# Front of an attention and gated layer: the flag, the statistics, the bias parts and TensorE's fillers rearranged; ends of the gated layer reordered

## The chip, the core and the metric

One core of one Trainium2 chip. The metric is the device time of one execution in microseconds (us), the median of several runs. TensorE does the matmuls, VectorE, ScalarE and POOL (GpSimd) the elementwise work, SyncE issues most transfers between HBM and the on-chip memories.

## The reference

x is 2048 rows of 256 numbers. Attention and gated layer both read the normalised rows, and both results are added to x.

```python
xn = layernorm(x)
q, k, v = xn @ Wq + bq, xn @ Wk + bk, xn @ Wv + bv      # 16 query heads, 4 key heads, 16 wide
q_hat, k_hat = q / (norm(q) + 1e-6), k / (norm(k) + 1e-6)
q_r, k_r = rope(q_hat * alpha * sqrt(16)), rope(k_hat)
attn = softmax(where(causal, q_r @ k_r.T / sqrt(16), -inf))
y = (attn @ v) @ Wo + bo
gate, up = split(xn @ ternary(w_gate_up).T)             # 1024 hidden each
h = silu(gate) * up
out = x + y + (h * rsqrt(mean(h * h) + eps)) @ ternary(w_proj).T
```

## The kernel before, in words

The rows lie in 16 blocks of 128, four blocks make a chunk (`NCH` = 4 chunks, `BPC` = 4 blocks). Each engine has its own program; the order is written out by hand, and semaphores join the engines. An operation wrapped in `link` also waits for its own end before the next one of that engine.

**Front.** SyncE loads x in four chunks, with the projection weights behind the first and the rope tables behind the second. ScalarE issues alpha's load, broadcast to 128 partitions, and the three bias loads. VectorE (`guard_scales`) takes the largest |alpha|, sets `bigf` if it is above a bound, and works out scales; TensorE and VectorE read the flag and branch: the usual branch uses no row maxima. VectorE's `statistics(b0, b1)` works out mean and reciprocal root (`rsqrt`, three Newton steps) of each row, in three sets: blocks 0 to 3, 4 to 7, 8 to 15; each set ends with an increment of `rstd_ready`. The normalised blocks `xn` are made by VectorE (0 and 1), ScalarE (2 to 7: `normal`) and POOL (8 to 15). POOL first splits the biases into three bf16 parts (six operations, L458 to L463, `bias_ready`), then alpha's scales and shifts. TensorE turns pairs of blocks (`x_turn`, L1078), multiplies them with the weights (`qkv_block`, L1084) and adds the biases by a matmul (`qkv_bias`, L1087); ScalarE copies the results, for the first eight blocks with their squares (`square`, L572). TensorE's `keep_warm` (L1096) issues transposes of the identity whose result nobody reads: `WARM` = 22 at the start, 6 after the fourth block. ScalarE's order per pair is: copies of the turned rows, square and copy of two blocks, then two normals; the squares of blocks 2 and 3 stand behind the normals of blocks 4 and 5.

VectorE then does for chunk 0 the sums of squares (L720), norms and scaling (`rope_a`), rotation (`rope_b`) and the split into parts (`rope_c`). TensorE turns these parts in five units ("T", L1108 and L1112), VectorE and ScalarE copy them out of PSUM (`turn_out`). Scores, unit transposes and other short results share three PSUM slots, taken in the order of the plan; a slot's next user waits for the engine that empties it.

**Attention.** `attention_plan` lists the steps: "S" scores of a key block against 512 queries (L1212), ScalarE's exponential (L632), POOL's causal mask (L508), "V" the product with the values (L1233), two steps behind. "T" units of chunk 1 are spread by `TURN_IN_0` into the last steps of chunk 0; the rest stand behind its last "V". When a group of four heads is done, its accumulator is copied to `yraw`, by ScalarE in chunk 0 (`LASTV0`), by VectorE in later chunks (L1010), and SyncE's two transfers bring numerator and denominator to `ynum` and `yden`; `normalise` divides (L865, L866), and the out projection (L1144) follows.

**Gated layer.** 32 tiles (4 chunks, 8 hidden tiles of 128): `gate_up(n)` (L1283, eight matmuls), ScalarE's silu (L646), VectorE's product (L1042) to `hbuf`, its high part by ScalarE (L652) and low part by VectorE (L1047), ScalarE's square (L655), POOL's running sum of squares `ssum` (L534, L537), and `down` five tiles later (L1299). `gate_up(n)` waits for the product of tile n - 2. The last chunk's normalisation of its second half stands at tiles 2 and 3, in two pieces of 256 columns, ahead of that tile's product; its out projection at tile 4. At a chunk's end TensorE sums `ssum` over the partitions (`sum_squares`, L1266), VectorE works out the reciprocal root (`inverse_rms`) and adds the scaled result to x (`final`, L922), block by block. SyncE writes chunks 0 to 2 whole and the last chunk in four transfers (L426).

## Time and profile before

| | us |
|---|---|
| median of 3 runs (424.65 to 425.61) | 425.49 |
| the profiled execution | 423.58 |
| its span, first to last instruction | 421.8 |
| TensorE matmul busy | 375.6 (89%) |
| ScalarE busy | 336.9 (80%) |
| VectorE busy | 278.3 (66%) |
| POOL busy | 140.6 (33%) |
| chain that ended last, by engine | PE 39%, ACT 32%, issue 13%, DVE 10%, POOL 3% |

In the rows further down PE is TensorE's matmuls, PEld its weight loads, DVE VectorE, ACT ScalarE, SP SyncE. L12 is line 12 of the kernel before. In brackets stands how long the engine had idled, and what ended the wait. Times within the execution are counted from the span's start.

### The profile page before, as it was taken

The numbers are of one execution on the slowest core, as the hardware profiler recorded it, in microseconds if no ns is written. First come the engines' busy times: TensorE is split into PE (matmuls) and PEld (weight loads), VectorE is DVE, ScalarE is ACT, GpSimd is POOL, SyncE is SP. The second block draws the span as 40 slices with busy tenths as digits, with TensorE's granted clock in tenths as the row PEclk, the third lists the DMA queues.
The fourth block names the chain that finished last, engine by engine and source line by source line (L and its number), as shares of the span: only waits on it lengthen the run. The fifth ranks groups of instructions, "written<-read, shape, count | busy, mean of one in ns | idle before, by whom it ended". The sixth has DMA issues, their size and how long they took to land.

```text
span 421.8 us, 7397 instructions
## 1 busy us (share of the span) xinstructions
PE 375.6 (89%) x2814; PEld 149.9 (36%) x2814; DVE 278.3 (66%) x585; ACT 336.9 (80%) x432; POOL 140.6 (33%) x195
## 2 busy tenths in 40 slices
PE   4696888799999999898999899899899899999993
PEld 4364424124322331211214211212133556665662
DVE  4999896997341349996040999995522957666673
ACT  1286798997799989999998999999997565666560
POOL 5740276143122041223310610502002454645561
PEclk9699999999999999999999999999999999999998
DMA  5600002000182000128000102020000000101011
GB/s 152 174 2 0 1 31 73 2 0 2 49 141 63 0 2 26 51 51 172 4 27 0 51 25 76 27 75 2 26 2 26 0 2 1 52 1 51 0 52 54
DMA packets 27945, 16.26 MB, mean 39 GB/s; under 512 B 18559, under 2 KB 25346, under 8 KB 27906
## 3 DMA queue, kind: packets, MB, share of 16 engines
q1 hardware_dynamic: 27744, 15.73, 13.8%
q8 instruction: 24, 0.39, 0.4%
q14 instruction: 15, 0.12, 0.1%
q10 hardware_dynamic: 162, 0.01, 0.0%
HBM read 6.30 MB, written 2.10 MB: 20 GB/s over the span
## 4 chain that ended last, share of the span: by engine, by line
PE 39%; ACT 32%; issue 13%; DVE 10%; POOL 3%; DMA 1%; POOLq 0%; DVEq 0%; ACTq 0%
ACT probs L632 31%; PE pp L1283 12%; PE pp L1233 8%; PE pp L1299 5%; PE pp L1212 5%; PE pp L1144 4%; POOL probs L508 3%; PE pp L1084 2%; DVE stats L682 1%; DMA alpha<-in_L_attn_alpha_dram 1%; PE pp L1112 1%; DVE nva L673 1%; DVE nvb L674 1%; PE pp L1266 1%; PE pp L1253 1%
## 5 line engine op out<-in xcount | busy, mean ns | idle before, releaser
L632 ACT ACTIVATE probs<-pp 128x1024 f32<-128x1024 f32 x272 | 252.4, 1150 | 11.5 <-PE pp L1212 11.5
L1233 PE MATMUL pp<-probs,vst 128*32 128x512 f32 (+3 forms) x1280 | 146.3, 539 | 8.4 <-POOL probs L508 8.3
L508 POOL TENSOR_SCALAR_AFFINE_SELECT probs<-probs 128x256 f32<-128x256 f32 (+1 forms) x112 | 56.7, 524 | 216.4 <-ACT probs L632 213.8
L1212 PE MATMUL pp<-stacks 64*128 64x512 f16 (+3 forms) x640 | 97.9, 351 | 15.0 <-ACT probs L632 5.6
L1212 PEld LDWEIGHTS pp<-stacks 64*128 64x128 f16 x640 | 24.9, 93 | 137.3 <-ACT probs L632 117.6
L537 POOL TENSOR_TENSOR probs<-probs 128x512 f32<-128x512 f32 x28 | 42.7, 1526 | 35.7 <-ACT probs L655 35.5
L1283 PE MATMUL pp<-xh,qkv 128*128 128x512 f16 x128 | 48.5, 379 | 1.4 <-DVE probs L1042 1.4
L1283 PE MATMUL pp<-xl,qkv 128*128 128x512 f16 x128 | 48.5, 379 | 0.0
L1233 PEld LDWEIGHTS pp<-probs,vst 128*32 128x32 f32 x1280 | 26.9, 108 | 54.3 <-issue 37.5
L646 ACT ACTIVATE probs<-pp 128x512 f32<-128x512 f32 x32 | 19.1, 597 | 30.7 <-PE pp L1283 30.5
L1042 DVE TENSOR_TENSOR probs<-probs,pp 128x512 f32<-128x512 f32 x32 | 21.9, 684 | 20.3 <-ACT probs L646 17.4
L1010 DVE COPY yraw<-pp 128x512 f32<-128x512 f32 x12 | 8.3, 688 | 37.6 <-PE pp L1233 37.6
L1299 PE MATMUL pp<-qkv,stacks 128*128 128x256 bf16 x256 | 32.5, 273 | 0.0
L865 DVE RECIPROCAL yden<-yden 128x512 f32<-128x512 f32 (+1 forms) x9 | 26.9, 2990 | 7.6 <-DMA yden<-yraw 7.6
L1299 PEld LDWEIGHTS pp<-qkv,stacks 128*128 128x128 f16 x256 | 25.1, 98 | 8.6
L1084 PE MATMUL pp<-wqkv,xT 128*128 128x384 f32 x64 | 25.8, 531 | 0.5 <-ACT probs L632 0.5
L1047 DVE TENSOR_TENSOR stacks<-probs,stacks 128x512 f16<-128x512 f32 x32 | 24.8, 776 | 0.1
L976 DVE TENSOR_TENSOR x<-pp,x 128x512 f32<-128x512 f32 x6 | 4.1, 691 | 28.7 <-PE pp L1144 21.3
L652 ACT CAST stacks<-probs 128x512 f16<-128x512 f32 x32 | 19.6, 611 | 3.8 <-DVE probs L1042 3.8
L655 ACT ACTIVATE probs<-probs 128x512 f32<-128x512 f32 x32 | 20.2, 630 | 0.0
L1283 PEld LDWEIGHTS pp<-xh,qkv 128*128 128x128 bf16 x128 | 12.8, 100 | 14.2 <-DVE probs L1042 1.9
L1283 PEld LDWEIGHTS pp<-xl,qkv 128*128 128x128 bf16 x128 | 12.5, 98 | 12.0
(150 smaller groups left out, 375.7 us busy)
## 6 DMA issues: line engine op xcount, KB each, us to landing
x<-in_L_attn_x_dram SPq DMA_DIRECT2D x4, 512.0 KB, 5.8
w<-in_L_ffn_w_gate_up_dram SPq DMA_DIRECT2D x8, 256.0 KB, 2.7
ynum<-yraw SPq DMA_DIRECT2D x16, 128.0 KB, 2.7
yden<-yraw SPq DMA_DIRECT2D x16, 128.0 KB, 2.8
out_dram<-x SPq DMA_DIRECT2D x3, 512.0 KB, 3.2
w<-in_L_ffn_w_proj_dram SPq DMA_DIRECT2D x4, 256.0 KB, 2.7
out_dram<-x SPq DMA_DIRECT2D x4, 128.0 KB, 2.8
wqkv<-in_L_attn_Wq_dram SPq DMA_DIRECT2D x1, 256.0 KB, 4.9
```

Source lines behind the costliest of these rows:

```text
L508: nc.gpsimd.affine_select(out=d, in_=d, compare_op=ALU.is_ge, fill=0.0, base=0, pattern=[[0, d.shape[1]], [1, BLK]], channel_multiplier=-1 ...
L537: nc.gpsimd.tensor_tensor(ssum[:, c % 2, :], ssum[:, c % 2, :], sq[:, n % 2, :], ALU.add).then_inc(ssum_ready, 1)
L632: nc.scalar.activation(probs_v[:, n % PRING, 2 * p:2 * p + 2, :], pair(SLOT[("S", n, p)])[:, :, :], ACT.Exp, scale=exp_scale).then_inc(pro ...
L655: nc.scalar.activation(sq[:, m % 2, :], hbuf[:, m % 3, :], ACT.Square).then_inc(sq_ready, 1)
L865: link(nc.vector.reciprocal(den, den))
L1042: nc.vector.tensor_tensor(hbuf[:, n % 3, :], silu[:, n % 2, :], pp[:, 2 * (n % 2) + 1, :], ALU.mult).then_inc(h_ready, 1)
L1047: nc.vector.tensor_tensor(hparts[:, m % HR, 1, :], hbuf[:, m % 3, :], hparts[:, m % HR, 0, :], ALU.subtract).then_inc(lo_ready, 1)
L1084: mm(dst, xT[:, a, BLK * b:BLK * (b + 1)], wqkv[:, a, :], start=a == 0, stop=False)
L1212: ins = mm(pair(SLOT[u])[:, j, col:col + CH - q0], kst[rows, i, BLK * s:BLK * (s + 1)], qst[rows, c % 2, RATIO // 2 * i + p, q0:CH], start ...
L1233: ins = mm(acc(i)[32 * r:32 * r + 32, q0:CH], vst[:, s, i, :], probs_v[:, n % PRING, bank, col:col + CH - q0], start=s == 0, stop=n == LAS ...
L1283: ins = mm(pp[:, 2 * (n % 2) + half, :], wguT[:, a, F * half + 128 * ht:F * half + 128 * (ht + 1)], part[:, a, CH * c:CH * (c + 1)], start ...
L1299: ins = mm(pp[:, 4 + tb, 0:C], hparts[:, n % HR, k, BLK * tb:BLK * (tb + 1)], wpT[:, ht, :], start=ht == 0 and k == 0, stop=ht == NHT - 1 ...
```

## The change

- `large_flag`: ScalarE first loads alpha into one row (`arow`, 64 bytes), VectorE works the flag out of it on one partition; the broadcast load is issued second. `guard_scales` keeps the scales and moves behind the first statistics and VectorE's two normalised blocks.
- Statistics of blocks 4 to 15 are one set; `rstd_ready` has two steps in place of three. ScalarE's normals of blocks 4 to 7 and POOL's of 8 to 15 wait for the second.
- POOL waits for the first set before its six bias operations.
- `WARM` is 36, 24 and 12; the third stands ahead of the plan's first step, behind the last copy of the projected rows.
- Chunk 1's units are all copied by VectorE, one is turned a step earlier; the third and fourth accumulator of chunk 0 are copied by VectorE (`LASTV0` halved).
- The last chunk's second normalisation is in four pieces of 128 columns, at tiles 1, 2, 3 and 3, behind that tile's product and low part; the out projection waits for one piece per block.
- At the end POOL's sum of the last tile goes. TensorE adds that tile's squares by four more products, and does so one tile earlier in its order; the last two tiles' `down` are interleaved by block.
- The last four output transfers are issued by SyncE (blocks 12 and 14) and ScalarE (13 and 15).

```diff
-WARM = [22, 6]
+LAST_Y = {1: [0], 2: [1], 3: [2, 3]}
+WARM = [36, 24, 12]
-TURN_IN_0 = {11: 2}
+TURN_IN_0 = {10: 1, 11: 2}
...
-        BY_ACT = [("T", c, UNITS[j]) for c in (0, 1) for j in (1, 3)]
+        BY_ACT = [("T", 0, UNITS[j]) for j in (1, 3)]
...
-        LASTV0 = [LASTV[(0, i)] for i in range(RATIO)]
+        LASTV0 = [LASTV[(0, i)] for i in range(RATIO // 2)]
...
-            for b in range(BPC * (NCH - 1), NBLK):
+            for b in range(BPC * (NCH - 1), NBLK, 2):
...
             pool.wait_ge(bias_in, 16 * 3)
+            pool.wait_ge(rstd_ready, 1)
...
             pool.wait_ge(escale_ready, 1)
-            pool.wait_ge(rstd_ready, 1)
...
-            pool.wait_ge(rstd_ready, 3)
+            pool.wait_ge(rstd_ready, 2)
...
-            for n in range(NCH * NHT):
+            for n in range(NCH * NHT - 1):
...
+            act.dma_start(arow[0:1, :], alpha_d[None, :]).then_inc(arow_in, 16)
             act.dma_start(alpha[:, :], alpha_d[None, :].broadcast_to([128, HEADS])).then_inc(alpha_in, 16)
...
-                    if i >= 2:
-                        act.wait_ge(y_in[i % 2], 32)
...
+            for b in range(BPC * (NCH - 1) + 1, NBLK, 2):
+                act.wait_ge(final_ready, b + 1)
+                act.dma_start(out_v[:, b, :], x[:, b, :]).then_inc(out_done, 16)
...
+            def large_flag():
+
+                row, low = arow[0:1, :], amax[0:1, :]
+                link(nc.vector.scalar_tensor_tensor(out=row, in0=row, scalar=-1.0, in1=row, op0=ALU.mult, op1=ALU.min))
+                link(nc.vector.tensor_reduce(low, row, AX.X, ALU.min))
+                nc.vector.tensor_scalar(bigf[0:1, :], low, -BOUND_OK, None, ALU.is_lt).then_inc(big_ready, 1)
...
-                nc.vector.tensor_scalar(bigf[:, :], amax[:, :], -BOUND_OK, None, ALU.is_lt).then_inc(big_ready, 1)
...
-                    dve.wait_ge(down_done, BPC * (NHT * (c + 1) - 1) + tb + 1)
+                    dve.wait_ge(down_done, BPC * (NHT * (c + 1) - 1) + tb + 1 if c < NCH - 1 else BPC * (NHT * NCH - 2) + 2 * (tb + 1))
...
-            dve.wait_ge(alpha_in, 16)
-            guard_scales()
+            dve.wait_ge(arow_in, 16)
+            large_flag()
...
-                statistics(BPC, 2 * BPC)
-                statistics(2 * BPC, NBLK)
-                dve.wait_ge(rstd_ready, 3)
+                dve.wait_ge(alpha_in, 16)
+                guard_scales()
+                statistics(BPC, NBLK)
+                dve.wait_ge(rstd_ready, 2)
...
-                            if c:
+                            if p >= 2:
...
-                                if p == RATIO:
-                                    dve.wait_ge(acc_out, RATIO)
+                                if p == 2:
+                                    dve.wait_ge(acc_out, 2)
...
-                    if n in (2, 3):
-
-                        normalise(NCH - 1, 1, CH // 2 * (n - 2), CH // 2 * (n - 1))
...
+                    for k in LAST_Y.get(n, []):
+
+                        normalise(NCH - 1, 1, BLK * k, BLK * (k + 1))
...
-                    if c == NCH - 1 and tb == BPC // 2:
-                        pe.wait_ge(y_ready, 2 * (c + 1) + 1)
+                    if c == NCH - 1 and tb:
+                        pe.wait_ge(y_ready, 2 * (c + 1) + tb)
...
                 pe.wait_ge(qkv_ready, FIRST_Q)
+                keep_warm(WARM[2])
...
-                    pe.wait_ge(ssum_ready, NHT * (c + 1))
+
+                    last = c == NCH - 1
+                    pe.wait_ge(ssum_ready, NHT * (c + 1) - last)
+                    if last:
+                        pe.wait_ge(sq_ready, NCH * NHT)
...
+                        if last:
+                            ins = mm(pp[:, SS_BANK, tb:tb + 1], sq[:, (NCH * NHT - 1) % 2, cols], ones[:, :],
+                                     start=False, stop=True)
...
+                def down_last():
+
+                    for ready in (hi_ready, lo_ready):
+                        pe.wait_ge(ready, NCH * NHT)
+                    for tb in range(BPC):
+                        for n in range(NCH * NHT - 2, NCH * NHT):
+                            down_block(n, tb)
...
-                    if n == NCH * NHT + DLAG - 2:
+                    if n == NCH * NHT + DLAG - 3:
                         sum_squares(NCH - 1)
-                    if n >= DLAG:
+                    if DLAG <= n < NCH * NHT + DLAG - 2:
                         down(n - DLAG)
+                down_last()
```

## Rows read from the trace of the kernel before

**Rows 1.** Chain of waits, 0 to 60 us: start us, length us, engine, tile, line

```profile
0.80 4.62 DMA alpha<-in_L_attn_alpha_dram
...
9.35 0.18 DVE n L687
...
13.34 0.17 DVE nmr L689
...
21.88 0.65 DVE mv L685 x8
...
25.18 1.50 DVE n L720
...
28.62 0.52 DVE nvb L674
...
30.06 0.25 DVE nvb L674
...
40.77 1.86 PE pp L1108 x16
```

**Rows 2.** Timeline, 0 to 14 us: start us, length us, engine, line, operation, output and input

```profile
4.95 4.95 PE L1096 MATMUL pp<-identf 128*128 128x128 f32 x22 [4.95 <-POOL vst L451]
...
7.50 1.41 DVE L682 BATCH_NORM_STATS2 stats<-x 128x6 f32<-128x256 f32 x4 [0.85 <-DMA x<-in_L_attn_x_dram]
...
8.95 1.17 POOL L458 TENSOR_SCALAR brow<-bqkv 96x384 bf16<-96x384 f32 x1 [3.03 <-DMA bqkv<-in_L_attn_bv_dram]
```

**Rows 3.** Timeline, 30 to 50 us: the first scores

```profile
46.75 1.03 PE L1212 MATMUL pp<-stacks 64*128 64x512 f16 x8
```

**Rows 4.** Chain of waits, 325 to 352 us

```profile
327.72 1.68 DVE yden L865
...
330.41 0.69 DVE probs L1042
...
333.04 3.45 PE pp L1144 x16
```

**Rows 5.** Chain of waits, 380 to 423 us

```profile
409.13 1.64 POOL probs L537
...
412.49 1.07 PE pp L1266 x8
...
413.58 0.23 DVE n L913
```

**Rows 6.** SyncE's last four issues (L426), and one of them in the timeline

```profile
DMA to landing us min/median/max: 2.0/2.8/3.6
...
417.69 1.74 SPq L426 DMA_DIRECT2D out_dram<-x  x1
```

**Rows 7.** Timeline, 14 to 30 us, and ScalarE's alone, 20 to 27 us

```profile
14.85 0.91 POOL L463 TENSOR_TENSOR brow<-bqkv,brow 32x384 bf16<-32x384 f32 x1
...
16.26 4.81 PE L1084 MATMUL pp<-wqkv,xT 128*128 128x384 f32 x8
...
22.65 1.12 ACT L567 ACTIVATE probs<-x,nmr,rstd 128x256 f32<-128x256 f32 x2
22.69 1.45 PE L1084 MATMUL pp<-wqkv,xT 128*128 128x384 f32 x4
...
24.14 0.82 PE L1096 MATMUL pp<-identf 128*128 128x128 f32 x6
...
24.34 0.46 ACT L572 ACTIVATE rb<-pp 128x320 f32<-128x320 f32 x1
...
25.26 4.33 POOL L483 TENSOR_SCALAR probs<-x,rstd,nmr 128x256 f32<-128x256 f32 x8 [6.50 <-DVE nmr L689]
```

**Rows 8.** Busy time by stretch: stretch, length, engines (with instructions), granted clock, DMA

```profile
12.00:14.00 2.00, 0.00 (x0) 0.00 (x0) 1.75 (x8) 0.47 (x1) 1.83 (x3) 0.85 0.80 259
```

**Rows 9.** DMA issues at 0.8 us: transfer, queue, KB, us to landing

```profile
x<-in_L_attn_x_dram SPq DMA_DIRECT2D x1, 512.0 KB, 6.4
```

**Rows 10.** Timeline of TensorE, 60 to 73.5 us: the first scores of chunk 1

```profile
73.18 0.60 PE L1212 MATMUL pp<-stacks 64*128 64x512 f16 x4 [0.79 <-DVE stacks L332]
```

More of the change, by code:

```diff
@@ L134, in layer_kernel @@
         alpha = sb("alpha", [128, HEADS], f32)
+        arow = sb("arow", [128, HEADS], f32)
         cost = sb("cost", [128, NBLK, D], f32)
@@ L215, in layer_kernel @@
         x_in = [sem(f"x_in{c}") for c in range(NCH)]
-        alpha_in, wqkv_in, table_in = sem("alpha_in"), sem("wqkv_in"), sem("table_in")
+        arow_in, alpha_in, wqkv_in, table_in = sem("arow_in"), sem("alpha_in"), sem("wqkv_in"), sem("table_in")
         bo_in, wo_in, w_in = sem("bo_in"), sem("wo_in"), sem("w_in")
@@ L1189, in project_and_attend @@
                         if c < 2:
-                            pe.wait_ge(turned_out_act, 2 * (c + 1))
+                            pe.wait_ge(turned_out_act, 2)
                         else:
@@ L1262, in sum_squares @@
                 def sum_squares(c):
-                    pe.wait_ge(ssum_ready, NHT * (c + 1))
+                    last = c == NCH - 1
+                    pe.wait_ge(ssum_ready, NHT * (c + 1) - last)
+                    if last:
+                        pe.wait_ge(sq_ready, NCH * NHT)
                     for tb in range(BPC):
-                        ins = mm(pp[:, SS_BANK, tb:tb + 1], ssum[:, c % 2, BLK * tb:BLK * (tb + 1)], ones[:, :],
-                                 start=True, stop=True)
+                        cols = slice(BLK * tb, BLK * (tb + 1))
+                        ins = mm(pp[:, SS_BANK, tb:tb + 1], ssum[:, c % 2, cols], ones[:, :], start=True, stop=not last)
+                        if last:
+                            ins = mm(pp[:, SS_BANK, tb:tb + 1], sq[:, (NCH * NHT - 1) % 2, cols], ones[:, :],
+                                     start=False, stop=True)
                     ins.then_inc(ss_psum, 1)
@@ L1286, in gate_up, with down_block @@
                         ins.then_inc(done, 1)
+                def down_block(n, tb):
+                    ht = n % NHT
+                    for k in range(2):
+                        ins = mm(pp[:, 4 + tb, 0:C], hparts[:, n % HR, k, BLK * tb:BLK * (tb + 1)], wpT[:, ht, :],
+                                 start=ht == 0 and k == 0, stop=ht == NHT - 1 and k == 1)
+                    ins.then_inc(down_done, 1)
                 def down(n):
@@ L1297, in down @@
                     for tb in range(BPC):
-                        for k in range(2):
-                            ins = mm(pp[:, 4 + tb, 0:C], hparts[:, n % HR, k, BLK * tb:BLK * (tb + 1)], wpT[:, ht, :],
-                                     start=ht == 0 and k == 0, stop=ht == NHT - 1 and k == 1)
-                        ins.then_inc(down_done, 1)
+                        down_block(n, tb)
[4 more added lines that the diff above has]
+                        for n in range(NCH * NHT - 2, NCH * NHT):
+                            down_block(n, tb)
                 for n in range(NCH * NHT + DLAG):
```

## The prediction

> **What bounds the kernel now.** I read the chain of waits first, for three stretches: the front (0 to 50 us), the start of the gated layer (325 to 352) and the end (380 to 423). In the front the chain is VectorE almost alone. It waits for alpha's broadcast load, which lands at 5.42 (0.80 + 4.62), works on the scales until 6.65, branches, and starts the first chunk's statistics at 7.50; the small operations that turn them into a reciprocal root run from 9.35 to 13.51. The last set of statistics ends near 25.16, the row sums of the squares start at 25.18, the first transposes of the rotated rows at 40.77 and the first scores at 46.75 [rows 1, 2, 3]. From there to the gated layer ScalarE's exponentials and TensorE alternate, and no edit but one small group touches that stretch, so I let a gain in the front be carried through it unchanged. In the gated layer TensorE is the chain except where VectorE's reciprocals hold it. At the end the chain leaves TensorE for POOL's last sum, TensorE's column sums, VectorE's reciprocal root, the four final products and the last output transfers [rows 4 to 6].
>
> Then the timeline of these stretches, for what stands beside the chain. POOL's bias operations run from 8.95 to 15.76 [rows 2, 7], on top of VectorE's small operations: a set of 13 took 4.16 us (9.35 to 13.51), where the same 13 with POOL idle took 2.63 us (from 21.88 + 0.65 to 25.16) [rows 1]. The same is seen again where POOL normalises (25.26 to 29.59) [rows 7]: one step of the root on 80 columns costs 0.52 us inside that stretch and 0.25 after it [rows 1]. And TensorE's clock: it idles from 9.90 (4.95 + 4.95) until the first normalised pair, about 14.4, and its granted clock is down to 0.85 in the mean of 12 to 14 us [rows 2, 8]; the eight matmuls of the first two blocks then take 4.81 us, while four take 1.45 later [rows 7], that is 0.60 against 0.36 us each, the 1.2 and the 2.4 GHz level.
>
> **Front, part by part.**
> Flag from one row: the load in front of the chain is 64 bytes in place of 8 KB, so it lands ahead of 5.42. But the statistics need x as well, and x's first chunk lands 6.4 us after its issue at 0.80, at 7.20 [rows 9]. The start moves from 7.50 to about 7.25: 0.25 us, whatever the flag gains. What is late next is that load. The scales' 1.2 us (5.42 to 6.65) [rows 1, 2] less the flag's 0.15 is not saved, only moved behind the first two normalised blocks.
> POOL's biases behind the first statistics: that set falls from 4.16 to 2.6 us. With 0.25 it is ready at 13.51 - 0.25 - 1.56 = 11.7. The six bias operations took 6.8 us (8.95 to 15.76) [rows 2, 7], so they end at 11.75 + 6.8 = 18.6. TensorE waits for them in front of the first bias matmul.
> TensorE kept warm: 22 filler transposes took 4.95 us (0.225 each) [rows 2], six later ones 0.82 with the tail, 0.12 to 0.14 each [rows 7]. 36 last to 11.8 at the mixture and to 13.05 at the slow price; the first normalised pair is due at 11.7 + 0.9 = 12.6, so they cost between 0 and 0.4. The first two blocks then cost 2.9 in place of 4.81 and end near 16.7, which is early: the biases come at 18.6. So warm blocks earn nothing here by themselves; the bias matmul moves from about 20.6 to 18.6, and then ScalarE's squares and copies of two blocks end at 20.4.
> Later statistics in one set: VectorE does after 11.7: two normalised blocks 0.9, scales 1.1 to 1.8 beside POOL (1.5 taken, since the rows beside POOL are 1.6 times as long), statistics of 12 blocks 4.1 (1.41 for 4), their aggregates 0.9 (0.65 for 8) [rows 1, 2], one small set, 2.6 to 4.2. I take 3.1, as POOL is still at work on alpha's parts for two thirds of it. That ends at 22.2 (21.2 to 23.4), against 25.16: 3 us. But the order of ScalarE now matters. It normalises blocks 4 and 5 ahead of the squares of blocks 2 and 3, and the middle set used to release these normals before ScalarE came to them. From their start (22.65) to the end of the fourth square (24.34 + 0.46) are 2.15 us [rows 7]. Released at 22.2, the squares end at 24.35, and VectorE idles until then: the row sums start at 24.4 in place of 25.18, 0.8 us earlier. **That new wait takes most of what the set saves.**
> POOL's normals (4.33 us) then run from 22.2 to 26.5, while VectorE's steps on 80 columns begin at 25.9. Seven steps ran beside POOL before, at about 0.25 more each; one or two do now. That is 1.1 to 1.4 back, 1.1 taken. The rotated rows are ready 1.9 earlier.
> The Trainium skill, page "SBUF — State Buffer", section on the engine and DMA sides, says that a GpSimd operation and a VectorE operation with two SBUF inputs lock each other out of a shared port for a whole instruction; by the rows above the trace agrees, and the sum needs only the rows.
> Fillers 24 and 12: TensorE is in order, so 24 after the fourth block (done at about 22.1) last until 25.1 (0.12 each) or 25.4; the third pair of transposes stood at 24.8 before. ScalarE is the later one here (normals 6 and 7 until 25.7), so blocks 4 to 9 move by 0 to 0.5 only. They end at 37.0 in place of 37.4, the last copy at 37.5, and the 12 fillers at 39.0. The rotated rows' transposes start at 39.05 in place of 40.77, and at the upper level: 16 took 1.86 [rows 1], so the five units' 48 some 5.5, and the clock gives back 0 to 2.7 of the 5.98 us to the first scores. I take 0.4, since the units wait for VectorE's copies, which fill their slots in turn and are only 1.9 earlier themselves. The first scores are at 39.05 + 5.6 = 44.65 in place of 46.75. **Front: 2.1 us**, from 1.0 (late release, fillers at the slow price) to 2.8 (release at 21.2; then TensorE's queue decides).
>
> **Middle.** ScalarE gives two accumulator copies and two unit copies to VectorE, and one unit is turned a step earlier. The scores of chunk 1 start at 73.18 after VectorE's last unit copy [rows 10]. TensorE's work between 66.4 and that point is the same; VectorE has one copy more behind the last two units. I get 73.25: taken as 0, between 0.5 lost (both copies queue behind the last unit) and 0.5 gained.
>
> **Gated layer.** Two reciprocals of 256 columns (1.68 us) hold the product that TensorE waits for, and the out projection's 3.45 us end at 336.50 [rows 4]. Now the product goes first, and four pieces of 128 columns follow. Halving them costs between nothing (4.4 us in all, reciprocals and products) and 0.9 in fixed parts. With four products of 0.6 to 0.7 between them the last piece is ready at 334.5 to 335.4, and the projection's last quarter (0.86) ends at 335.4 to 336.3. TensorE fills its earlier gap but then waits for the pieces. **0.3 us**, from -0.3 (POOL beside the pieces) to 1.1.
>
> **End.** POOL's last sum goes: TensorE's column sums waited until 412.49; the sum before ends at 410.77 [rows 5]. They are 16 instead of 8 matmuls (1.07 each eight), so the root starts at 410.85 + 2.0 = 412.9 in place of 413.58. The last two tiles' products, in the new order, end at 415.6 with the fourth block, the first final product is due at 415.35 and takes its block from 414.3: hidden, and 0.3 is lost if it isn't. **0.65.** The outputs: four transfers by SyncE, whose third issue took 1.74 us, from 417.69, so the fourth went out at 419.5; landings are 2.0 to 3.6 us behind an issue [rows 6]. With two each on SyncE and ScalarE, the last issue follows the last product: 416.6 + 0.5 = 417.15, landing by 419.8 at 2.6. The last one landed about 421.45: 1.65 less, of which 0.65 is counted. **1.0**, from 0 (the long issue recurs on the last transfer) to 1.4.
> The Trainium skill, page "DMA: Bandwidth & Descriptors", section "Issuing engines are not separate DMA queues", says the same 16 engines carry all transfers and a second issuer saves only issue time, usually small. By that rule this term would be near 0; here the row shows an issue of 1.74 us, and that makes it the issuer's time that is saved.
>
> **Sum.** 2.1 + 0 + 0.3 + 0.65 + 1.0 = 4.05. Against the profiled execution (span 421.8, 423.58 in all, so 1.8 outside the span): 419.5. That execution is 1.9 below the median of the runs, 425.49; I take the gain from the median: 421.4.
>
> **The rivals.**
> Late release: guard, statistics and small set on VectorE are stretched by POOL so that blocks 4 and 5 are released at 24 or later; then the squares end as late as before and the front gives 0.2. Rows for it: the set beside POOL, 4.16 us. Against: only part of the work is small operations. Total 2.1, 423.4. Chance 0.12.
> The split of the outputs saves nothing, since 1.74 us is a property of the third transfer and not of its issuer: total 3.05, 422.4. Chance 0.17. It is the skill's rule of the paragraph above.
> The front is not led by VectorE alone and gives all of it: if the row sums start with the statistics at 22.2, 3.3 to 4 us; total 5.5, 420.0. Chance 0.10.
> Slower: TensorE now idles 2 us between its first two blocks (16.7) and the biases (18.6). If the granted clock falls there, blocks 2 and 3 cost 0.95 more each, 24 fillers 2.4 more, the remaining blocks start 4 us late and T starts near 45. The scores come 3.8 later than before; less the end's 1.95, the kernel is 1.9 slower, 427.4. It decides only if the clock falls in a gap shorter than the 3.5 us that stood before the fall in [rows 8]. Chance 0.05.
>
> **How the numbers follow.** The forecast has 0.56: 420.0 to 423.2 by its terms. The range takes in late release and the full gain: 419.2 to 424.2; the slower rival and half of the tails stay out. About 0.3% is what a measurement of this kernel tells from no change, 1.3 us. Faster by more than that (below 424.2): 0.89; within: 0.06; slower: 0.05.
>
> **What would show it.** First statistics at about 7.25, biases starting at 11.8 and ending near 18.6; ScalarE idle until the second set ends (22.2), row sums at 24.4 behind ScalarE's fourth square; clock 1.00 from 10 to 45 us; first scores at 44.65 relative to the span's start; out projection ending at 336.3 less the front's gain; POOL out of the last chain, no issue of over 1 us among the last four. It is wrong if the biases end after 20.2 (then they lead), if the clock dips, or if a stretch between 75 and 320 us changes its length by more than 0.5.

## The result, and the profile after

The changed kernel takes 421.28 us in the median of five runs (420.91 to 423.73), the kernel before 425.34 beside it: ratio 0.9926, interval 0.9904 to 0.9948, a gain of 0.7%. The same kernel in a second series (`after_again`, below) gives 0.9928, and its median is 3.05 us below that of before where the first is 4.1. The forecast was 421.4. Two runs far outside the rest, 893.62 us of `y_halves` and 444.42 us of the kernel before, were in a slow state of the chip and are left out of all medians and ratios.

| | before | after |
|---|---|---|
| profiled execution | 423.58 us | 421.28 us |
| its span | 421.8 | 419.5 |
| TensorE / ScalarE busy | 375.6 / 336.9 | 380.6 / 334.1 |
| VectorE / POOL busy | 278.3 / 140.6 | 277.5 / 138.7 |

The profiled executions lie 2.3 us apart, since that of before was one of its shorter ones. In the three series timed later, 25 of its 44 runs have a mean granted clock of 0.973 to 0.980 and take 424.85 to 426.20 us; the other 19, like the profiled one, have 0.984 to 0.989 and take 422.98 to 425.08. None of the 11 runs of the changed kernel is below 0.985. So some 1.8 us of the gain of 4.1 is in no stretch of the table below: it goes with a lower clock in most runs of before, and where in the execution that clock falls isn't known, as no such run was profiled. Cut at the same events, the two profiled spans differ so (us):

| stretch | before | after | gained |
|---|---|---|---|
| start to the first scores | 46.75 | 42.04 | 4.71 |
| to the first scores of chunk 1 | 26.43 | 26.79 | -0.36 |
| attention, to the first gated matmul | 249.52 | 250.00 | -0.48 |
| to the first gated matmul behind the out projection | 13.63 | 16.19 | -2.56 |
| to the last reciprocal root | 77.25 | 76.46 | 0.79 |
| to the first final product | 2.43 | 2.44 | -0.01 |
| to the end of the span | 5.79 | 5.58 | 0.21 |

So one stretch gave 4.71, and another took 2.56 of it back. The attention stretch scatters: over all profiles here it is 249.5 to 251.0 long, 250.92 in the second profile of the changed kernel itself. That is half of the scatter between single runs, and it is why the stretches below are compared by their own length. The front scatters less: the six kernels whose front is that of the changed kernel have their first scores at 42.04 to 42.62.

The front, timeline of the changed kernel, 0 to 14 us (start, length, engine, line, operation, output and input):

```profile
0.79 0.54 ACTq L545 DMA_DIRECT2D arow<-in_L_attn_alpha_dram  x1
...
1.36 0.39 ACTq L546 DMA_DIRECT2D alpha<-in_L_attn_alpha_dram  x1
...
2.01 0.17 DVE L700 SCALAR_TENSOR_TENSOR arow<-arow 1x16 f32<-1x16 f32 x1 [0.69 <-DMA arow<-in_L_attn_alpha_dram]
...
4.88 1.41 DVE L687 BATCH_NORM_STATS2 stats<-x 128x6 f32<-128x256 f32 x4 [2.34 <-DMA x<-in_L_attn_x_dram]
...
9.49 1.27 POOL L461 TENSOR_SCALAR brow<-bqkv 96x384 bf16<-96x384 f32 x1 [3.58 <-DVE nmr L694]
```

The flag is done at 2.5, and then VectorE idles until x's first chunk lands. That happens at 4.86 and not at 7.2 [rows 2, 9]: the statistics start 2.6 us earlier. The set of 13 small operations behind it now takes 2.5 us (6.74 to 9.28) where it took 4.16 [rows 1].

The same timeline, 14 to 26 us, and the first scores:

```profile
16.28 0.50 PE L1098 MATMUL pp<-brow,bsel 65*128 65x384 bf16 x2 [0.52 <-POOL brow L466]
...
19.39 0.17 DVE L694 SCALAR_TENSOR_TENSOR nmr<-mv,rstd 128x12 f32<-128x12 f32 x1
19.53 2.78 PE L1107 MATMUL pp<-identf 128*128 128x128 f32 x24
19.60 1.09 ACT L570 ACTIVATE probs<-x,nmr,rstd 128x256 f32<-128x256 f32 x2 [1.42 <-DVE nmr L694]
19.67 4.33 POOL L485 TENSOR_SCALAR probs<-x,rstd,nmr 128x256 f32<-128x256 f32 x8 [0.41 <-DVE nmr L694]
...
21.27 0.44 ACT L575 ACTIVATE rb<-pp 128x320 f32<-128x320 f32 x1
...
21.84 1.49 DVE L730 TENSOR_REDUCE n<-rb 128x80 f32<-128x1280 f32 x1 [2.28 <-ACT rb L575]
```
```profile
42.04 1.03 PE L1224 MATMUL pp<-stacks 64*128 64x512 f16 x8
```

Read it from the bottom: the row sums have waited 2.28 us for ScalarE's square, and ScalarE had itself waited for the joined set (`nmr`) with two normals ahead of its squares. It is the late release of the forecast. Ahead of the joined set the chain of waits leaves VectorE:

```profile
4.28 3.81 SPq L383
...
9.14 4.94 DMA x<-in_L_attn_x_dram
...
14.10 1.42 DVE stats L687 x4
```

SyncE needs 3.81 us to issue the second rope table, so x's last chunk is issued at 9.14 and lands at 14.08, and only then can VectorE start the last four blocks. In the changed kernel that costs almost nothing (VectorE would be ready at about 14.0, at 0.35 us a block from 11.20); in the profiles where this chunk lands later the first scores are later too, from 14.08 and 42.04 here to 14.36 and 42.40 in `y_halves` and 15.01 and 42.75 in `warm_old` (below). With the first chunk early, the last one is the next limit of the joined set.

The gated layer: chain of waits of the changed kernel, 318 to 340 us (start, length, what).

```profile
323.86 0.87 DVE yden L875
...
326.90 0.87 DVE yden L875
...
330.41 1.18 DVE ynum L876
...
331.64 3.54 PE pp L1155 x8
```

And its busy time by stretch (stretch, length, then PE, PEld, DVE, ACT, POOL with their instructions, granted clock, DMA share, GB/s):

```profile
10.00:14.00 4.00, 3.76 (x26) 3.12 (x25) 3.78 (x16) 2.13 (x5) 3.74 (x4) 1.00 0.99 293
...
34.00:40.00 6.00, 4.27 (x55) 3.57 (x54) 5.90 (x12) 3.15 (x5) 0.00 (x0) 1.00 0.00 0
...
330.00:332.00 2.00, 0.36 (x1) 0.36 (x2) 1.97 (x3) 0.10 (x1) 1.26 (x1) 0.85 0.00 0
332.00:334.00 2.00, 2.00 (x6) 1.55 (x6) 1.93 (x4) 0.00 (x0) 0.00 (x0) 0.50 0.00 0
334.00:336.00 2.00, 2.00 (x9) 1.21 (x8) 0.78 (x1) 0.00 (x0) 0.00 (x0) 0.80 0.00 0
```

Before, 16 matmuls of the out projection took 3.45 us [rows 4]; now 8 of them take 3.54. They come behind a gap of TensorE, and the granted clock is at its lower level (0.50, 1.2 GHz) while they run. In the front it is 1.00 throughout.

The end, timeline of the changed kernel, 409 to 420 us:

```profile
409.50 0.38 PE L1283 MATMUL pp<-ones,probs 128*128 128x1 f32 x2
...
411.48 0.22 DVE L923 TENSOR_SCALAR n<-pp,heps 128x4 f32<-128x4 f32 x1 [1.49 <-PE pp L1285]
...
413.92 1.66 DVE L932 SCALAR_TENSOR_TENSOR x<-pp,nvy,x 128x256 f32<-128x256 f32 x4
414.43 1.13 SPq L428 DMA_DIRECT2D out_dram<-x  x2
414.82 1.13 ACTq L660 DMA_DIRECT2D out_dram<-x  x2
```

POOL has left the chain: TensorE's sums run straight behind its other work and the root starts when they end, as forecast. The four issues are short now (0.34 to 0.37 us each, against 1.74 for the longest before [rows 6]), and still the span ends 5.58 us behind the first final product, against 5.79.

### The profile page after: what moved, and what is told of

The parts are those of the page before. It is cut to its first block, busy times and chain, and to the rows that moved or that the text cites. A ratio compares the mean times of both kernels' runs of the same rounds, so it can differ in the third digit from the quotient of the medians.

```text
span 419.5 us, 7494 instructions
## 1 busy us (share of the span) xinstructions
PE 380.6 (91%) x2866; PEld 153.5 (37%) x2866; DVE 277.5 (66%) x582; ACT 334.1 (80%) x428; POOL 138.7 (33%) x194
## 4 chain that ended last, share of the span: by engine, by line
PE 41%; ACT 32%; issue 12%; DVE 9%; POOL 3%; SPq 2%; DMA 1%; ACTq 0%; DVEq 0%
ACT probs L633 31%; PE pp L1302 12%; PE pp L1245 9%; PE pp L1310 6%; PE pp L1224 6%; PE pp L1155 4%; POOL probs L510 3%; PE pp L1095 2%; DMA x<-in_L_attn_x_dram 1%; SPq L383 1%; PE pp L1283 1%; PE pp L1265 1%; DVE yden L875 1%; DVE stacks L1055 1%; PE pp L1123 0%
## 5 line engine op out<-in xcount | busy, mean ns | idle before, releaser
L633 ACT ACTIVATE probs<-pp 128x1024 f32<-128x1024 f32 x272 | 252.2, 1153 | 16.2 <-PE pp L1224 16.1
L539 POOL TENSOR_TENSOR probs<-probs 128x512 f32<-128x512 f32 x27 | 40.8, 1512 | 38.5 <-ACT probs L656 38.5
L1021 DVE COPY yraw<-pp 128x512 f32<-128x512 f32 x14 | 9.6, 689 | 38.3 <-PE pp L1245 38.2
L1095 PE MATMUL pp<-wqkv,xT 128*128 128x384 f32 x64 | 23.8, 497 | 0.8 <-ACT probs L633 0.5
L1155 PE MATMUL pp<-wo,ynum 128*128 128x256 f32 x64 | 17.4, 419 | 2.1 <-DVE ynum L876 2.1
L1302 PEld LDWEIGHTS pp<-xh,qkv 128*128 128x128 bf16 x128 | 12.8, 100 | 12.8 <-issue 0.4
(154 smaller groups left out, 375.6 us busy)
```

The source lines that it names most:

```text
L539: nc.gpsimd.tensor_tensor(ssum[:, c % 2, :], ssum[:, c % 2, :], sq[:, n % 2, :], ALU.add).then_inc(ssum_ready, 1)
L633: nc.scalar.activation(probs_v[:, n % PRING, 2 * p:2 * p + 2, :], pair(SLOT[("S", n, p)])[:, :, :], ACT.Exp, scale=exp_scale).then_inc(pro ...
L1095: mm(dst, xT[:, a, BLK * b:BLK * (b + 1)], wqkv[:, a, :], start=a == 0, stop=False)
L1155: ins = mm(dst[:, j // 2, C * (j % 2):C * (j % 2 + 1)], ynum[:, t, BLK * tb:BLK * (tb + 1)], wo[:, t, :], start=t == 0, stop=t == 1)
L1302: ins = mm(pp[:, 2 * (n % 2) + half, :], wguT[:, a, F * half + 128 * ht:F * half + 128 * (ht + 1)], part[:, a, CH * c:CH * (c + 1)], start ...
```

## The experiments

Each kernel was timed beside the kernel before. Ratios are to it, with their 95% intervals. "First scores" and the other stretches are those of the table above.

**1. The change once more, and its four pieces undone.** `after_again` is the changed kernel unaltered.

> The changed kernel once more, unaltered, as the base of this comparison. Theory A (the changed kernel's x chunk lands early because alpha's 128 broadcast packets are no longer issued together with it): first statistics start at 4.9 us again, as in its first trace, and time 421.3, within 0.5. Theory B (x's landing varies from execution to execution by itself): the start lies anywhere between 4.8 and 7.5 us, and the times scatter over 2 us or more. Both: the out projection of the last chunk is stretched by a fall of TensorE's clock at about 331.7 us, as in the first trace.

Measured: 421.9 us, 0.9928 (0.99 to 0.9956). The first statistics start at 4.89 again, as theory A has it, and the granted clock is 0.50 from 334 to 336 us, in the out projection's second half, as in the first profile. First scores 42.22, gated stretch 15.87, attention stretch 250.92.

`y_halves`: the last normalisation in two halves at tiles 2 and 3, ahead of the product, as before.

```diff
-LAST_Y = {1: [0], 2: [1], 3: [2, 3]}
+LAST_Y = {}
+                    if n in (2, 3):
+                        normalise(NCH - 1, 1, CH // 2 * (n - 2), CH // 2 * (n - 1))
-                    if c == NCH - 1 and tb:
-                        pe.wait_ge(y_ready, 2 * (c + 1) + tb)
+                    if c == NCH - 1 and tb == BPC // 2:
+                        pe.wait_ge(y_ready, 2 * (c + 1) + 1)
```

> The changed kernel with the last chunk's second normalisation as before: two pieces of 256 columns ahead of the products of tiles 2 and 3. Theory A (the four pieces keep TensorE waiting for 2.1 us, its granted clock falls and the out projection's second half costs 3.5 in place of 1.8 us): 2.5 us faster than the changed kernel, about 418.8, 13.8 us from the gated layer's first matmul to the end of the out projection. Theory B (the stretch grew because the whole front came earlier and the clock fell for another reason): no gain, 421.3, and the clock falls there again.

Measured: 419.42 us, 0.988 (0.9852 to 0.9908). The gated stretch is 13.64 us again, against 16.19, 15.87 and 16.28 in the three kernels with four pieces and no filler. Its chain, 318 to 340 us:

```profile
324.35 1.67 DVE yden L875
...
329.68 3.45 PE pp L1158 x16
```

All 16 matmuls stand in one piece behind TensorE's own work. The four pieces cost 2.2 to 2.6 us; the rest of the experiments build on `y_halves`, except where told.

**2. Where the 2.5 us of the pieces go.** `pieces_warm`: the changed kernel, with fillers in TensorE's gap.

```diff
                 for tb in tbs:
+                    if c == NCH - 1 and tb == 2:
+                        keep_warm(16)
```

> The changed kernel with its four pieces, and 16 transposes as filler in the out projection of the last chunk, ahead of its third block (1.86 us at full clock, in a gap of 2.14). It parts the 2.5 us that the pieces cost. Clock theory: the granted clock stays at 1.0 through 328 to 336, the last 8 matmuls take 1.8 us instead of 3.54, and from the first gated matmul to the next behind the projection it takes 14.5 us instead of 16.2; time 419.5 to 420. Order theory: the third piece is ready only behind the VectorE work of tile 3 (331.58, or 12.75 us after the first gated matmul, where y_halves has its second half ready at 11.20); that part, some 1.0 to 1.5 us, stays. If the clock had nothing to do with it: 16.2 stays.

Measured: 421.02 us, 0.99 (0.9872 to 0.9928). The gated stretch is 14.98 us. Its timeline and busy time by stretch:

```profile
330.85 1.91 PE L1107 MATMUL pp<-identf 128*128 128x128 f32 x16
...
331.93 1.18 DVE L876 TENSOR_TENSOR ynum<-ynum,yden 128x128 f32<-128x128 f32 x1
...
333.17 2.32 PE L1157 MATMUL pp<-wo,ynum 128*128 128x256 f32 x8 [0.40 <-DVE ynum L876]
```
```profile
332.00:334.00 2.00, 1.60 (x11) 1.20 (x9) 1.97 (x2) 0.00 (x0) 0.96 (x1) 1.00 0.00 0
334.00:336.00 2.00, 1.94 (x10) 1.10 (x9) 1.97 (x4) 0.00 (x0) 0.00 (x0) 1.00 0.03 8
```

The clock stays at 1.00, and the 8 matmuls take 2.32 us in place of 3.54: 0.9 to 1.3 us of the loss was the clock (15.87 to 16.28 less 14.98). The other 1.34 stays (14.98 less 13.64), and it goes with the order: the third piece is ready 12.8 us after the first gated matmul (333.11 less 320.34), the second half of `y_halves` 11.2 after it. The clock theory had 14.5 for this stretch; both halves of the loss are real. Fillers are no cure here, as the kernel with halves is 1.3 us better without any.

**3. The flag's load and the landing of x.** `alpha_first` is `y_halves` with the two loads of alpha in the other order.

```diff
-            act.dma_start(arow[0:1, :], alpha_d[None, :]).then_inc(arow_in, 16)
             act.dma_start(alpha[:, :], alpha_d[None, :].broadcast_to([128, HEADS])).then_inc(alpha_in, 16)
+            act.dma_start(arow[0:1, :], alpha_d[None, :]).then_inc(arow_in, 16)
```

> As y_halves, and alpha's broadcast load is issued ahead of the one-row load, so its 128 packets start together with x's again. Theory A (they delay x): x's first chunk lands at 6.5 to 7.2 us and the first statistics start as late, 2 us slower than y_halves. Theory B (x's landing is not affected by them): statistics start where the landing or the flag lets them, near 4.9, and the time is that of y_halves.

Measured: 421.27 us, 0.993 (0.9906 to 0.9953); first scores 44.78 against 42.40 of `y_halves`. The first issues, of `alpha_first`:

```profile
x<-in_L_attn_x_dram SPq DMA_DIRECT2D x1, 512.0 KB, 6.1
alpha<-in_L_attn_alpha_dram ACTq DMA_DIRECT2D x1, 8.0 KB, 4.6
```

x lands at 6.90, theory A. But this is not all that is late in it. TensorE idles 1.80 us before the biases are ready at 18.3, and its granted clock falls:

```profile
18.00:20.00 2.00, 1.69 (x5) 1.13 (x6) 1.69 (x12) 1.32 (x4) 1.70 (x6) 0.74 0.00 0
20.00:22.00 2.00, 2.00 (x5) 0.95 (x4) 1.02 (x5) 1.01 (x3) 1.86 (x5) 0.50 0.00 0
```

The matmuls of blocks 2 and 3 take 2.29 and 1.83 us on the chain of waits, 1.29 each in that of `act_order` at 1.00, and behind them TensorE leads the chain, with the 24 and the 12 fillers on it (2.62 and 1.50 us). So the 2.4 us at the first scores are not the landing alone: the row sums start 1.8 later (24.01 against 22.18), and some of that is clock.

`flag_only` is the kernel before with nothing but the row, the flag from it, and the scales moved behind the first two normalised blocks; three sets, old fillers and old ends stay.

```diff
+            act.dma_start(arow[0:1, :], alpha_d[None, :]).then_inc(arow_in, 16)
             act.dma_start(alpha[:, :], alpha_d[None, :].broadcast_to([128, HEADS])).then_inc(alpha_in, 16)
...
-            dve.wait_ge(alpha_in, 16)
-            guard_scales()
+            dve.wait_ge(arow_in, 16)
+            large_flag()
...
+                dve.wait_ge(alpha_in, 16)
+                guard_scales()
                 statistics(BPC, 2 * BPC)
```

> The kernel before with one part of the change alone: the flag from one row, its load issued first, the broadcast load second, and the scales' operations behind VectorE's two normalised blocks. Theory A (the order of the loads is the larger part of the front's gain): first statistics at 4.9 instead of 7.5, row sums near 23.1 instead of 25.2, first scores near 44.7, kernel 2 us faster than before. Theory B (the prediction: x's landing at 7.2 follows as next and leaves 0.25 us): statistics at 7.2, and the kernel no faster than by 0.3 us.

Measured: 422.55 us, 0.9961 (0.994 to 0.9981); first scores 44.02, 2.73 us ahead of the kernel before. Its first issues:

```profile
x<-in_L_attn_x_dram SPq DMA_DIRECT2D x1, 512.0 KB, 3.9
```

x is issued at 0.80 in every one of these kernels. Issued together with alpha's broadcast it landed at 7.2 (before) [rows 9] and 6.90 (`alpha_first`); with the 64-byte row in the first place and the broadcast 0.57 us later it landed between 4.67 and 4.89 in the twelve others. The order of two small loads on ScalarE's queue moves a 512 KB load on SyncE's by 2.1 to 2.5 us. The runs show that it does, not how.

`flag_only` also shows what the fillers are against. Its busy time by stretch:

```profile
34.00:36.00 2.00, 0.00 (x0) 0.00 (x0) 1.97 (x2) 0.00 (x0) 0.00 (x0) 0.62 0.00 0
36.00:38.00 2.00, 0.00 (x0) 0.00 (x0) 1.93 (x6) 1.41 (x3) 0.00 (x0) 0.50 0.00 0
38.00:40.00 2.00, 1.86 (x18) 1.90 (x19) 1.91 (x5) 0.24 (x1) 0.00 (x0) 0.50 0.00 0
```

TensorE has nothing to do from 34 to 38, and the unit transposes behind it run at 1.2 GHz. The low clock costs little here: from the first of them to the first scores it takes 5.88 us, against 5.52 in `warm_old` and 5.71 in `y_halves` at 1.00.

**4. The joined set.** `three_sets`: `y_halves` with blocks 4 to 7 and 8 to 15 apart again.

```diff
-                statistics(BPC, NBLK)
-                dve.wait_ge(rstd_ready, 2)
+                statistics(BPC, 2 * BPC)
+                statistics(2 * BPC, NBLK)
+                dve.wait_ge(rstd_ready, 3)
```

> As y_halves, with the statistics of blocks 4 to 15 in two sets as before. Theory A (the joined set saves one set of 13 small operations, and only part of it is lost to ScalarE's later normals): the last set ends near 23.3, row sums start there instead of at 22.2 behind ScalarE's squares, POOL's normals run beside the norm steps again, first scores 1.5 to 2.3 us later than in y_halves. Theory B (ScalarE's wait takes it all): row sums and first scores within 0.3 us of y_halves.

Measured: 420.36 us, 0.9894 (0.9871 to 0.9917); first scores 43.86, 1.46 behind `y_halves`. Its timeline:

```profile
17.97 1.12 ACT L570 ACTIVATE probs<-x,nmr,rstd 128x256 f32<-128x256 f32 x2
...
22.55 0.17 DVE L694 SCALAR_TENSOR_TENSOR nmr<-mv,rstd 128x8 f32<-128x8 f32 x1
22.75 1.49 DVE L730 TENSOR_REDUCE n<-rb 128x80 f32<-128x1280 f32 x1
```

ScalarE is released 2.0 us earlier than in `y_halves` (17.97 against 19.94), and it is no use: VectorE is busy with its own sets until 22.72. The joined set puts the row sums 0.57 earlier (22.18) though it releases ScalarE late; the other 0.9 are found behind them: POOL's eight normals start at 20.01 in place of 22.83, and no step of VectorE on 80 columns takes 0.50 us or more beside them but one, where in `three_sets` five do.

**5. POOL's biases and the fillers.** `bias_free`: `y_halves`, with POOL's wait for the first set moved behind the bias operations. `warm_old`: `y_halves` with the fillers of before and none in the third place.

```diff
             pool.wait_ge(bias_in, 16 * 3)
-            pool.wait_ge(rstd_ready, 1)
...
             pool.wait_ge(escale_ready, 1)
+            pool.wait_ge(rstd_ready, 1)
```

> As y_halves, with POOL's bias operations no longer behind the first statistics. Theory A (x now lands so early that the first set is over when the bias loads land at 8.5): the operations start near 8.8 instead of 9.5, the first set is stretched by at most 0.5 us, first scores within 0.4 us of y_halves. Theory B (as the prediction had it: the wait is worth 1.5 us): first set 4 us long, first scores 1 us later or more.

```diff
-WARM = [36, 24, 12]
+WARM = [22, 6, 0]
```

> As y_halves (normalisation in two halves), with TensorE's fillers as before: 22, 6 and none. Theory A (the fillers hold the clock): TensorE's granted clock falls ahead of the first blocks or of the five units, the first scores start 1 to 2 us later than in y_halves (42.4), and the kernel is as much slower. Theory B (with x earlier TensorE's idle stretches are short, so the clock stays up by itself and the fillers only fill): first scores within 0.3 us of 42.4, same time.

Measured: `bias_free` 419.25 us, 0.987 (0.9845 to 0.9894), first scores 42.20; `warm_old` 419.77 us, 0.9881 (0.9851 to 0.9911), first scores 42.75. Against the 42.04 to 42.62 of the kernels with an unaltered front neither is a difference that these runs can tell; in `warm_old` x's last chunk landed late, at 15.01. The timeline of `bias_free`:

```profile
8.47 1.17 POOL L460 TENSOR_SCALAR brow<-bqkv 96x384 bf16<-96x384 f32 x1 [2.55 <-DMA bqkv<-in_L_attn_bv_dram]
...
9.22 0.16 DVE L694 SCALAR_TENSOR_TENSOR nmr<-mv,rstd 128x4 f32<-128x4 f32 x1
```

The bias loads land at 8.5, and the first set is nearly done by then: with x early there is nothing left to keep POOL away from. And without the new fillers the clock was 1.00 in every stretch of the front of `warm_old` (10 to 44 us), with a gap of TensorE of 2.17 us in it. From the row sums to the first scores it took 20.19 us, `y_halves` 20.22. Once the rest of the front is rearranged, the gap of `flag_only` (32.3 to 38.1 us) has shrunk to these 2.17 us, and the fillers have nothing to keep up. That holds with x early; with x late, as in `alpha_first`, no kernel without the new fillers was run.

**6. The middle.** `mid_old`: `y_halves` with all of the middle edit undone.

```diff
-TURN_IN_0 = {10: 1, 11: 2}
+TURN_IN_0 = {11: 2}
-        BY_ACT = [("T", 0, UNITS[j]) for j in (1, 3)]
+        BY_ACT = [("T", c, UNITS[j]) for c in (0, 1) for j in (1, 3)]
-        LASTV0 = [LASTV[(0, i)] for i in range(RATIO // 2)]
+        LASTV0 = [LASTV[(0, i)] for i in range(RATIO)]
```

> y_halves with the whole middle edit undone: all four first accumulators of chunk 0 copied out by ScalarE again with their wait for the loads, two turns of chunk 1 by ScalarE, the turn back at step 11 alone. If the middle edit is worth nothing: from the first scores to the first scores of chunk 1 it takes 26.8 us, as in y_halves (42.40 to 69.19 is 26.79) and in flag_only, which has the old middle (26.76), and the time stays within 0.5 us of y_halves' 419.97. If the new middle cost something: 26.4, as in the kernel before (26.43), and 0.3 to 0.4 us less. If it gained: 27 or more.

Measured: 419.34 us, 0.9865 (0.9834 to 0.9897). The stretch is 26.76 us (42.10 to 68.86), against 26.79 with the edit: it is worth nothing. Nor is it what separates 26.79 from the 26.43 of before: `flag_only`, with the old middle too, has 26.76.

**7. One issuer for the outputs.** `no_split`: the changed kernel, pieces included, with all four last transfers on SyncE.

```diff
-            for b in range(BPC * (NCH - 1), NBLK, 2):
+            for b in range(BPC * (NCH - 1), NBLK):
...
-            for b in range(BPC * (NCH - 1) + 1, NBLK, 2):
-                act.wait_ge(final_ready, b + 1)
-                act.dma_start(out_v[:, b, :], x[:, b, :]).then_inc(out_done, 16)
```

> The changed kernel with all four last transfers issued by SyncE, as before. Theory A (the issuer was the limit): one issue takes over 1 us again and the end is 0.5 to 1.4 us later than in the changed kernel. Theory B (the transfers share the same engines and the last one's landing takes as long as they need together): the same time within 0.3 us, last landing 3 to 3.6 us behind the last product in either form.

Measured: 422.58 us, 0.9949 (0.993 to 0.9968); `after_again` beside it has 0.9928, and the intervals overlap. From the first final product to the end: 5.65 us with one issuer, 5.58 and 5.72 with two. SyncE's issues in `no_split`, from its timeline:

```profile
415.16 2.04 SPq L428 DMA_DIRECT2D out_dram<-x  x4
```

The four took 2.04 us together: the issue of 1.74 us [rows 6] didn't come again. In `flag_only`, which has one issuer too, it did, at the second transfer (SyncE's timeline):

```profile
414.54 1.72 SPq L427 DMA_DIRECT2D out_dram<-x  x1
```

So it stands in two of three profiles with one issuer, and in none of the eleven with two is an issue longer than 0.38 us: the split may well remove it. The end hardly gains by that. From the first final product to the end it takes 5.65, 5.79 and 6.47 us with one issuer, and with two 4.19 to 5.97, with 5.68 in the middle. The timed runs (0.7 us between the two medians, overlapping intervals) neither show a gain of 1 us nor exclude it. What sets the end is when the last transfer lands. ScalarE's two of the changed kernel, by line:

```profile
DMA to landing us min/median/max: 2.0/2.7/3.5
```

Its last took 3.5 us; in `alpha_first` both took about 2.0, and its span ends 4.2 us behind its first final product, not 5.6. The records show packets of instruction fetches on the same engines during the last transfers in the changed kernel (16 KB at 416.1, 1.3 us), and ahead of them in `alpha_first` (414.1). That they are the cause is only argued; no run tests it.

**8. A version with an earlier front.** `act_order`: `y_halves`, with ScalarE's normals of blocks 4 and 5 behind its squares of blocks 2 and 3.

```diff
-                if pb < 2:
+                if pb == 1:
+                    normal_pair()
                     normal_pair()
-                    if pb:
-                        normal_pair()
```

> y_halves, but ScalarE normalises blocks 4 and 5 only after it has squared and copied blocks 2 and 3 (before, its wait for the joined set of statistics stood ahead of them). Theory, late release: in y_halves the set ends at 19.90, ScalarE's two normals take 1.09 us, then come the squares, and VectorE idles 2.28 us until the row sums at 22.18. With the order turned, the fourth square waits for TensorE alone (bias matmul at 19.32), so that the row sums begin at 20.1, 2.1 us earlier, and the first scores at 40.4 instead of 42.4; the time 418.0. Rival: after the front another engine is next (TensorE's turn of blocks 4 and 5, the copies of rows 4 to 9, the high parts), and only 0 to 1 us is left at the first scores.

`act_order_warm`: also fewer fillers, and the biases free as in `bias_free`.

```diff
-WARM = [36, 24, 12]
+WARM = [22, 6, 12]
```

> act_order with less in the way of TensorE and POOL: 22 transposes as filler first, 6 behind the second pair of blocks and 12 at the end in place of 36, 24 and 12, and POOL's biases no longer behind the first set. If the 24 in the middle hold TensorE up (they take 2.78 us, 19.48 to 22.10, where blocks 4 and 5 have their normals at 21.03), the first scores come up to 0.4 us before those of act_order. If they keep its clock up and that is worth more, the granted clock falls below 1 before 40 us, and they come later. With none of it: within 0.3 us of act_order.

Measured: `act_order` 418.56 us, 0.9854 (0.9824 to 0.9885); `act_order_warm` 417.91 us, 0.9839 (0.9808 to 0.9869). Row sums at 20.26 and 20.01 against 22.18 of `y_halves`, first scores at 41.12 in both against 42.40. The chain of `act_order`, 0 to 43 us:

```profile
15.28 0.91 POOL brow L466
...
19.69 0.45 ACT rb L575
...
20.26 1.50 DVE n L729
...
22.62 0.51 DVE rb L675
23.16 0.55 DVE nva L677
23.73 0.51 DVE nvb L678
...
24.62 0.25 DVE nva L677
```

The wait of 2.28 us was the order of ScalarE's program: turned, 0.53 us of it is left and the row sums come 1.9 us earlier. Only 1.28 of it arrive at the first scores. POOL's normals don't move (they wait for the joined set), so VectorE's small steps now fall beside them: four take 0.51 to 0.55 us each, where one behind them takes 0.25. From the row sums to the scaled rows it is 7.50 us (20.26 to 27.76), in `y_halves` 6.85 (22.18 to 29.03). In this version the biases are on the chain. Freeing them with fewer fillers brings the row sums 0.25 earlier and the first scores not at all. Between the two medians the runs can't decide. Both are below the changed kernel, clear of its interval; below `y_halves` the times alone don't put them, as the intervals overlap, and the 1.28 us at the first scores are what shows the gain.

## Why the forecast held, and which of its steps did not

The time (421.28 against 421.4) came out by luck: errors of both signs cancel, and not even to the forecast gain. The stretches of the two profiles add up to 2.3 us, where 4.05 was forecast; the rest of the 4.1 between the medians goes with the lower clock in most runs of before, which the forecast didn't have. The second series has 3.05. Step by step:

- **Flag from one row, 0.25 us: wrong.** The step that failed is "What is late next is that load", with x's landing taken as fixed at 7.20. It took the duration of a transfer from the trace of before as a property of the transfer, though alpha's load was issued in the same instant and was part of the edit. `flag_only` measures 2.73 at the first scores, `alpha_first` 2.4 the other way, part of it clock.
- **Biases behind the first set, 1.56 us: gone.** The price was right (the set takes 2.5 us beside an idle POOL, 2.6 forecast), but the early x takes the set out from beside POOL by itself; in `bias_free`, which gives the wait up, the first scores are as early. With x late the set is 4.16 us long beside POOL (before) and 2.5 without it (`alpha_first`), but there the biases, held back to 11.53, lead the chain: what the wait is worth even then is open.
- **Joined set and late release: right in its mechanism.** VectorE idles until ScalarE's fourth square, which ends 2.1 us after ScalarE's two normals start; 2.15 was forecast. That the set itself can wait for x's last chunk was not in it. `three_sets` puts the whole at 1.46; the forecast had 0.8 at the row sums and 1.1 behind them from POOL's normals, where 0.57 and 0.9 were found.
- **Fillers, 0.4 us (0 to 2.7) from the clock: right in size, wrong in what brings it.** From the first unit transpose to the first scores it took 5.98 us before and takes 5.7 now, with the clock at 1.00; but `warm_old`, without the new fillers, needs 5.52. The rival in which the clock falls between 16.7 and 18.6 didn't come in the changed kernel: TensorE's gap was 0.52 us, since the biases were ready at 16.2. It came in `alpha_first`, where x is late and the gap 1.80, and cost much less than the 3.8 us it was priced at.
- **Front, 2.1 us: 4.71.** 2.4 to 2.7 of it is the landing of x. With x late (`alpha_first`) the front is nearly the one that was forecast, row sums at 24.01 (24.4) and first scores at 44.78 (44.65), though the clock had fallen on the way there. The rival "the front gives all of it" had the size (3.3 to 4) and not the cause: the row sums still wait 2.28 us for the square.
- **Middle, 0: right**, by `mid_old`. The attention stretch, taken as unchanged within 0.5, has changed by 0.48 in the first profile and by 1.4 in the second. It is 250.22 in `mid_old` too, so the middle edit isn't what does it; the cause stays open.
- **Gated layer, 0.3 us (-0.3 to 1.1): wrong, -2.56.** The step that failed is "With four products of 0.6 to 0.7 between them the last piece is ready at 334.5 to 335.4". The pieces are queued behind the products and low parts of tiles 1 to 3, VectorE has hardly a pause (1.97 of 2 us), and beside POOL a low part took 1.34 us in place of 0.68 and a piece's product 1.17 in place of 0.29. The third piece was ready at 331.59, 12.8 us after the first gated matmul, and the last at 332.77, 13.9 after it, where the forecast's 334.5 to 335.4 are 11.8 to 12.7; the second half was 11.2 after it with halves. And the forecast had said that TensorE "then waits for the pieces" without a price for its clock: 0.9 to 1.3 us, measured by `pieces_warm`. It had looked for a fall of the clock in the front alone.
- **End, 0.65 us: right**, 0.79 in the changed kernel and 0.74 to 0.79 in all but one of the others with that edit (0.2 in `after_again`).
- **Outputs, 1.0 us: not found, 0.2 in the profiles.** The step that failed is "that makes it the issuer's time that is saved": it took issue time saved for time gained at the end. The last landing decides, and it came 3.5 us behind its issue with two issuers. `no_split`, without the long issue, ends 5.65 us behind the first final product, the kernel before, with it, 5.79, and the changed kernel 5.58. The Trainium skill, page "DMA: Bandwidth & Descriptors", section "Issuing engines are not separate DMA queues", says that a second issuer saves only the time of initiating a transfer, which is usually small beside the transfer. The traces agree in the end that they show, though the issue itself was not small, 1.72 and 1.74 us in two profiles.

In sum, by the profiles: front 2.6 too low, gated layer 2.9 too high, outputs 0.8 too high, and 0.84 lost in the two stretches between, which the forecast had at 0.

## What to carry to other kernels

The landing time of a first load is no constant: an edit that changes which small loads are issued beside it can move it by 2 us, so test the order of the first issues before anything behind them. Where sets of work are joined to save fixed cost, look at who waits for the first part of the joined set, and move that waiter behind whatever else it could do: one exchange in ScalarE's order gave 1.28 us here. Small pieces placed behind an engine's other work came later here than large ones placed ahead of it, and if TensorE idles for them it can pay again in its clock. And add up the stretches before trusting a total: two profiles that explain 2.3 us stood under medians 4.1 apart.

## What was not expected of the hardware

- A broadcast of 8 KB issued on one queue at the same time as 512 KB on another makes the latter land at 6.90 to 7.2; issued 0.57 us later, behind a load of 64 bytes, at 4.67 to 4.89.
- TensorE's granted clock fell to 0.50 in a gap of 2.14 us in the gated layer, and the 8 matmuls behind it took 3.54 us; with 16 fillers in the gap it stayed at 1.00. A gap of 2.17 us in the front of `warm_old` (35.06 to 37.23) left it at 1.00, and behind one of 1.80 us in the front of `alpha_first` (16.51 to 18.31) it was 0.74 and then 0.50. The length of a gap by itself didn't decide.
- One issue of a 128 KB output transfer on SyncE took 1.74 and 1.72 us in two profiles, the others on SyncE 0.34 to 0.72.
- The last of four equal output transfers took 3.5 us to land in one execution and 2.0 in another, with the same issuers.
